# Slot attention with a routed feed-forward: order of the scores and two split products in the loop

### What does this kernel compute?

```python
Pn = rmsnorm(P, input_norm_w)
k_proj, v_proj = Pn @ Wk.T, Pn @ Wv.T
for _ in range(3):
    q_proj = rmsnorm(slots, slot_norm_w) @ Wq.T
    scores = einsum('bkd,bmd->bkm', q_proj, k_proj) * SCALE
    attn = softmax(scores, axis=-2)                 # over the 512 slots
    attn = attn / (sum(attn, axis=-1) + EPS)        # over the 32 context rows
    updates = einsum('bkm,bmd->bkd', attn, v_proj)
    r = sigmoid(xr + hr); z = sigmoid(xz + hz)      # x*: of updates, h*: of slots
    n = tanh(xn + r * hn)
    slots = (1 - z) * n + z * slots
```

### Which lines change?

The attention weights are written in two halves of the 256 columns, and the reset gate's products take each half as it comes, both batches of the first half ahead of the second. VectorE's copy of the negated maximum to the upper 64 partitions is done by ScalarE, in front of the exponential. The scores of a group are issued one place later: no longer at the end of a half (and ahead of the loop), but inside the next half, between its update and candidate products. New waits: VectorE waits for the scores' end, and ScalarE's tanh of the update gate, whose input shares a bank with them, too.

```diff
+    SLOT_HALVES = [slice(0, NH // 2), slice(NH // 2, NH)]
...
             def exps(g, t):
+                act.wait_ge(s["fmx"], t + 1)
+                nc.scalar.activation(nmax[g][KG:P, :], nmax[g][0:KG, :], ACT.Copy).then_inc(s["nmax"], 1)
                 act.wait_ge(s["nmax"], t + 1)
...
             def update(g, i, t):
                 act.wait_ge(s["zp"], k)
+                if i == 0:
+                    og, ot = (1, t) if g == 0 else (0, t + 1)
+                    if ot < ITERS:
+                        act.wait_ge(S[og]["scP"], ot + 1)
...
             def scaled_scores(g, t):
                 dve.wait_ge(s["rhoT"], t + 1)
+                dve.wait_ge(s["scP"], t + 1)
...
             def maxima(g, t):
-                dve.wait_ge(s["fmx"], t + 1)
-                v.tensor_copy(nmax[g][KG:P, :], nmax[g][0:KG, :]).then_inc(s["nmax"], 1)
...
             def attention(g, t):
-                v.scalar_tensor_tensor(out=attn[g][:, :], in0=ex[g][:, :], scalar=einv[g][:, 0:1],
-                                       in1=rhoT[g][:, :], op0=ALU.mult, op1=ALU.mult).then_inc(s["attn"], 1)
+                for cs in SLOT_HALVES:
+                    v.scalar_tensor_tensor(out=attn[g][:, cs], in0=ex[g][:, cs], scalar=einv[g][:, 0:1],
+                                           in1=rhoT[g][:, cs], op0=ALU.mult, op1=ALU.mult).then_inc(s["attn"], 1)
...
             def scores(g, t):
-                if t == 0 and g == 1:
-                    pe.wait_ge(S[0]["smax"], 1)
...
+                last.then_inc(s["scP"], 1)
...
             def attn_r(g, t):
-                pe.wait_ge(S[g]["attn"], t + 1)
-                pe.wait_ge(S[g]["hb"], BG * (t + 1))
-                for i in range(BG):
-                    attn_gate(g, i, 0, RV[i]).then_inc(S[g]["rh"], 1)
+                for k, cs in enumerate(SLOT_HALVES):
+                    pe.wait_ge(S[g]["attn"], 2 * t + k + 1)
+                    for i in range(BG):
+                        b = batch(g, i)
+                        if k == 0:
+                            pe.wait_ge(S[g]["hb"], BG * t + i + 1)
+                        for hf in range(2):
+                            p = hf * KG + i * M
+                            last = mm(RV[i][:, hf, cs], VW[b][p:p + M, 0:P], attn[g][p:p + M, cs],
+                                      start=False, stop=True, skip_group_check=True)
+                        if k == 1:
+                            last.then_inc(S[g]["rh"], 1)
...
             denominators(0, 0)
-            scores(1, 0)
             slots_z(0, 1, 0)
...
                 attn_r(g, t)
                 slots_z(g, 0, t)
                 attn_z(g, t)
+                scores(og, ot)
                 attn_n(g, t)
...
                 if t + 1 < ITERS:
-                    scores(g, t + 1)
                     mean_squares(g, t + 1)
```

More of the change, by code:

```diff
@@ L217, in slot_attention_and_switch_ffn @@
             sem(n) for n in ("cssq", "crho", "cnorm", "wtr", "wtr_c", "kv_p", "kv_c", "m_p", "m_c", "vw_p", "vw_c", "hb_set"))
-        names = ["h_ready", "sq", "ms", "msT", "mse", "rho", "rhoT", "smax", "nmax", "exp", "einv",
+        names = ["h_ready", "sq", "scP", "ms", "msT", "mse", "rho", "rhoT", "smax", "nmax", "exp", "einv",
                  "den", "denT", "denc", "deni", "rdT", "attn", "omax", "fmx", "fold",
@@ L1057, in scores @@
                     pe.wait_ge(vw_c, 1)
-                if t == 0 and g == 1:
-                    pe.wait_ge(S[0]["smax"], 1)
                 for hf, i in HS:
                     b, p = batch(g, i), hf * KG + i * M
-                    mm(sc_ps[p:p + M, :], Msc[:, b * M:(b + 1) * M], h[:, b, hf * NH:(hf + 1) * NH],
-                       start=True, stop=True)
+                    last = mm(sc_ps[p:p + M, :], Msc[:, b * M:(b + 1) * M], h[:, b, hf * NH:(hf + 1) * NH],
+                              start=True, stop=True)
+                last.then_inc(s["scP"], 1)
             def mean_squares(g, t):
```

### What did one profiled run look like?

The page is one execution under the profiler, slowest core; times in us unless marked ns, Lnnn a source line. Parts: engine busy times, 40 slices in busy tenths (PEclk is TensorE's granted clock), DMA queues, the critical chain, the costliest instruction groups (busy, mean ns, idle before and its releaser), DMA issues.

```text
span 139.5 us, 2803 instructions
## 1 busy us (share of the span) xinstructions
PE 126.0 (90%) x1055; PEld 89.1 (64%) x1055; DVE 94.7 (68%) x304; ACT 80.3 (58%) x156; POOL 33.8 (24%) x54
## 2 busy tenths in 40 slices
PE   6999989899899998998978997899999999699950
PEld 2563745564664754744834935699999899588730
DVE  2996665996996996997997899973780050053751
ACT  1668483846845765666538678761992273045440
POOL 5683802204005005005000240033000278500000
PEclk9999999999999999999999999999999999999997
DMA  3989990000000000000000000000102111102015
GB/s 103 264 237 323 389 354 30 0 0 7 0 0 0 5 0 0 0 2 5 0 0 0 0 0 0 5 0 2 42 2 73 42 38 44 34 6 75 20 55 150
DMA packets 9197, 8.05 MB, mean 58 GB/s; under 512 B 601, under 2 KB 7028, under 8 KB 9184
## 3 DMA queue, kind: packets, MB, share of 16 engines
q1 hardware_dynamic: 8492, 7.28, 16.2%
q0 software_dynamic: 256, 0.40, 1.1%
q10 hardware_dynamic: 436, 0.20, 0.5%
HBM read 6.43 MB, written 1.57 MB: 57 GB/s over the span
## 4 chain that ended last, share of the span: by engine, by line
PE 71%; DVE 12%; ACT 10%; issue 3%; DMA 2%; ACTq 0%; DVEq 0%
PE ps L1302 11%; PE ps L1288 11%; PE ps L1117 7%; PE ps L1110 6%; PE ps L1144 6%; PE ps L1136 5%; ACT r_b L420 4%; PE ps L1314 3%; PE ps L1218 3%; PE ps L1062 3%; PE ps L1181 2%; PE ps L1074 2%; DMA n_b<-in_ctx_dram 2%; PE ps L1049 2%; DVE ps L709 2%
## 5 line engine op out<-in xcount | busy, mean ns | idle before, releaser
L1288 PE MATMUL ps<-h,W_t 128*128 128x128 f32 x128 | 15.9, 279 | 0.0
L1144 PE MATMUL ps<-attn,VW 32*128 32x256 f32 x144 | 12.9, 426 | 3.3 <-DVE ps L709 2.4
L1288 PEld LDWEIGHTS ps<-h,W_t 128*128 128x128 f32 x128 | 15.0, 192 | 0.5 <-issue 0.3
L427 ACT ACTIVATE ps<-ps,half_b 128x512 f32<-128x512 f32 x12 | 7.9, 660 | 12.4 <-PE ps L1117 12.4
L1136 PE MATMUL ps<-h,whhT 128*128 128x256 f32 x48 | 13.6, 405 | 0.0
L1117 PE MATMUL ps<-h,whhT 128*128 128x256 f32 x48 | 13.3, 399 | 0.0
L344 POOL DMA_INDIRECT y_tok<-y_rows,row_of x8 | 8.5, 1057 | 17.1 <-DMA y_rows<-y_sb 15.0
L1144 PEld LDWEIGHTS ps<-attn,VW 32*128 32x128 f32 x144 | 5.6, 183 | 10.3 <-DVE ps L709 4.8
L420 ACT ACTIVATE r_b<-ps,half_b 128x512 f32<-128x512 f32 x12 | 7.6, 683 | 7.3 <-PE ps L1144 7.3
L1110 PE MATMUL ps<-h,whhT 128*128 128x256 f32 x48 | 11.7, 384 | 0.0
L1136 PEld LDWEIGHTS ps<-h,whhT 128*128 128x128 f32 x48 | 8.1, 189 | 4.7 <-DVE attn L644 1.7
(11 more groups left out here) (168 smaller groups left out, 259.0 us busy)
## 6 DMA issues: line engine op xcount, KB each, us to landing
W_t<-in_L_ffn_W_dram SPq DMA_DIRECT2D x1, 2048.0 KB, 9.1
x_tok<-in_x_dram SPq DMA_DIRECT2D x4, 256.0 KB, 3.9
out_dram<-h SPq DMA_DIRECT2D x4, 256.0 KB, 2.3
y_rows<-y_sb SPq DMA_DIRECT2D x4, 128.0 KB, 1.8
n_b<-in_L_xattn_gru_whh_dram SPq DMA_DIRECT2D x1, 192.0 KB, 4.0
n_b<-in_L_xattn_gru_wih_dram SPq DMA_DIRECT2D x1, 192.0 KB, 3.7
y_tok<-y_rows,row_of POOLq DMA_INDIRECT x8
n_b<-in_ctx_dram ACTq DMA_DIRECT2D x1, 64.0 KB, 2.9
```

Of the source, the lines that this page charges most:

```text
L427: nc.scalar.activation(HV[i], HV[i], ACT.Identity, bias=half_b[:, 2:3]).then_inc(s["hb"], 1)
L1144: last = mm(to[:, hf, :], VW[b][p:p + M, gate * P:(gate + 1) * P], attn[g][p:p + M, :], start=False, stop=True, skip_group_check=True)
L1288: last = mm(hid_bank[e][:, j * BG * CAP:(j + 1) * BG * CAP], W1_t[:, ex_, j * P:(j + 1) * P], rhs, start=True, stop=True)
```

### What were the times without the change?

| | |
|---|---|
| time, median of 3 | 141.43 us |
| profiled execution, its own time / its span | 141.26 us / 139.5 us |
| TensorE (PE) busy | 126.0 us, 90% |
| VectorE (DVE) busy | 94.7 us, 68% |
| ScalarE (ACT) busy | 80.3 us, 58% |
| GpSimd (POOL) busy | 33.8 us, 24% |
| reset, update and candidate products with attention (L1144), 32x256 | 144 matmuls, 12.9 us busy |
| products of slots, 128x256 (L1117, L1136, L1110) | 48 matmuls each, 13.3, 13.6, 11.7 us busy |
| VectorE, 128x512 (L716) | 12, mean 692 ns |
| chain that ended last | PE 71%, DVE 12%, ACT 10% |
| granted TensorE clock | 0.993 |

### What was predicted before the run?

It took the loop as bound by TensorE, about 10.0 us per half. Five halves at +0.15 (+0.75), start -0.1 and last half's reset gate -0.1 gave +0.55 us, so 142.0 us, range 140.7 to 143.2.

### Did it help?

The kernel now needs 0.53% more time.

The changed kernel takes 142.13 us (median of 37 runs, 141.62 to 144.18) against 141.46 us (37 runs) before: a ratio of 1.0053, with a 95% interval of 1.0037 to 1.0069. That is slower by about 0.7 us, 0.5%. The profiled execution took 142.04 us, with a span of 140.2 us (141.26 and 139.5 before).

The account below looks back on a forecast made before the run.

Parts of the forecast that it names:

- the 0.55 of the sum: Whole kernel: loop +0.75, start -0.1 and last half's earlier reset gate -0.1 us add up to +0.55 us.
- 5 halves x 0.15 = +0.75: In the loop: moved scores start the candidate product later, costing 0.15 us in each of five halves, +0.75 us.
- the gap: TensorE's 0.40 us idle between update and candidate products; scores need 0.57 us there, delaying the candidate product about 0.17 us.
- the transpose then ends as late as before, and it releases the update product: End of a half: split weights (some 0.66 us) keep VectorE's transpose of mean squares as late, holding the next update product.
- The copy on ScalarE comes behind the candidate's tanh, off the path: Copy of the maximum, 0.15 us on VectorE before: on ScalarE it follows the candidate's tanh and costs nothing.
- Dropping the scores there gives about 0.1 us: Ahead of the loop, where the update product waits for a VectorE transpose: no scores there gains about 0.1 us.
- Last half's earlier reset gate -0.1: Last half: the reset gate starts earlier, gaining 0.1 us.
- The case of a clearly slower kernel: Split reset product, with twice the weight loads, takes 0.2 us longer in six halves: about 143.1 us; chance of slower 0.20.
- The second idle place of TensorE, at the end of a half: End of a half: short idle as reset gate waits for attention weights, then next update product for VectorE's transpose.
- What the scores left behind: End of a half: the time freed by the scores was hidden by the weights' chain from denominators through VectorE (50.02 to 52.61).

Follow-up runs that it names:

- the later comparison on one chip: Changed kernel unchanged, timed again beside its versions with the first copy or all copies of the maximum back on VectorE: 142.21 us, ratio 1.0033 to the kernel before.

### Why the prediction hit the time, and by which wrong steps

The main cause of the slowdown that the runs show is the copy of the maximum ahead of the loop. On ScalarE it can only run behind a square, and the first exponential comes 0.35 us later. With this one copy of six put back on VectorE the kernel took 141.54 us beside 142.21 for the changed one (141.43 before; ratios 1.0006 and 1.0033, so 0.38 us). With the copy alone moved, and nothing else, it took 141.85 against 141.49 us (ratio 1.0024, 0.34 us). The prediction named 142.0 us, and 142.13 came out. That is luck: its sum forecast a loss of 0.75 us in the loop that isn't there and has no term for the copy ahead of the loop, which is. Between the first scores and the last candidate product the change costs 0.26 us, not the 0.55 of the sum; the rest of the measured 0.7 us has no shown cause. A half is one group of two batches in one iteration; the reset product and the candidate product are its first and its third product with attention.

- **"5 halves x 0.15 = +0.75" failed.** A half takes 10.01 us before and after. The prediction let the moved scores delay the candidate product by 0.15 to 0.17 us, and took the rest of the half as unchanged. The timelines have three terms. The scores delay it by 0.10 us (from update product to candidate product 2.28 us, before 2.18), and not 0.17, since they start 0.65 us behind the start of the attention product in front of them (44.98 to 45.63), before its row of 0.71 us has ended. The reset product starts 0.16 us earlier behind the candidate product (7.03 us, before 7.19). Its 16 smaller matmuls hold TensorE 0.05 us longer (0.69 us until the next group, before 0.64). The sum is 0.10 - 0.16 + 0.05 = -0.01 us. With the split undone a half took 10.09 us. So the scores do overflow the gap, as forecast, by half of what was forecast, and the split pays for it.
- **The step that failed inside this term** is "the transpose then ends as late as before, and it releases the update product". The prediction had the reset gate 0.15 us earlier, and 0.16 came; but it held this to be worth nothing, as the update product behind it would wait for VectorE's transpose of the mean squares. The update product started when TensorE was free, 0.69 us behind the reset product's start at 53.23; the transpose had ended at 53.80, 0.13 us before it. The weights were estimated at 0.66 us for the pair of halves. The pair took 0.61, and the transpose started 0.53 us behind the start of the pair, while the second half was still running. The mean squares ended at 53.25 and didn't hold it up. The Trainium skill, on the page "VectorE: DVE Perf Modes", section "The DRAIN you can't avoid", says that the VectorE operation behind another waits until the pipeline is empty, and that one that isn't held starts earlier. This trace agrees with the second, with the transpose at 53.36 and the pair ending at 53.44.
- **"The copy on ScalarE comes behind the candidate's tanh, off the path" was right for five copies and wrong for the sixth.** In the loop the exponential started later, and nothing followed. The kernel with the copy alone moved keeps 10.01 us per half. Ahead of the loop there is no tanh and no slack. Before, the exponential started 0.09 us before the square ended (18.21 against 17.67 + 0.63). After, the copy starts 0.03 us behind the square's end and takes 0.20 us, and the exponential starts 0.03 us behind it. The prediction read rows of one half in the middle, and one row ahead of the loop, and let the copy of the loop stand for all six. This missing term is +0.35 us, more than the whole 0.26 us between the marks.
- **"Dropping the scores there gives about 0.1 us" was right.** From the first exponential to the first reset product it is 4.43 us with the scores ahead of the loop, with the split too, and 4.31 without them.
- **"Last half's earlier reset gate -0.1" held by itself and was used up.** With split weights and the scores back in their old place, the fifth to the sixth reset product took 9.89 us against 10.00. In the changed kernel the last reset product also starts 0.15 us sooner behind the candidate product before it (7.04 against 7.19), but the scores (0.10) and the fifth reset product (0.05) take that back: 10.01 us. What had no term is that the split reset product of the last half is longer too (2.87 against 2.82 us to the candidate product).
- **The case of a clearly slower kernel didn't come about.** It asked for a split reset product that takes 0.2 us longer in each half; it takes 0.05.
- **The second idle place of TensorE, at the end of a half, isn't one.** Before the change its rows follow each other without a gap from the candidate product at 45.48 to the next reset product at 52.67. What the scores left behind was hidden all the same without the split: from candidate product to reset product it is 7.18 us with the split undone, and 7.19 before.

By the traces the change costs 63.22 - 62.96 = 0.26 us between the first scores and the last candidate product: +0.35 for the copy, -0.12 ahead of the loop, +0.03 in loop and last half. The 37 runs have 0.5 to 1.0 us (1.0037 to 1.0069), and the later comparison on one chip 0.2 to 0.8 (1.0012 to 1.0055), which holds 0.26. What the first measurement has above that stays open. The start of the first scores lay between 12.54 and 13.39 us in eleven traces, behind code that is equal in all, so in a pair of single profiles this scatter is larger than the effect. The length of the program is an open rival. The changed kernel reads 9 instruction packets instead of 8. The kernel before with 48 short matmuls behind its work, whose results nobody reads, also reads 9 and took 0.3 us more (1.0022, 1.0002 to 1.0042) with nothing changed between the marks. Kernels with 8 packets lost by the ratio what they lost between the marks, to 0.03 us; seven of eight comparisons with 9 packets show 0.18 to 0.49 us more than the marks, and the eighth 0.27 less.

### What carries over to other kernels?

A helper that is called in a loop and once ahead of it has two prices: read the rows of each place, and first those of the place without slack. A move that fills a gap on the busiest engine is worth nothing alone if the place that it leaves was covered by a chain on another engine. Here it needed the split of that chain's last step, the split needed it, and together they came out even. With effects under 0.5 us, compare the distance between marks inside the traces, not the starts and not the spans. Then set these distances beside the measured ratios: what the marks don't hold, here 0.2 to 0.5 us in most kernels with a longer program, is a result too.

### What did the runs show of the hardware that wasn't expected?

- **A tiny copy on ScalarE costs more than its row.** The 64x1 copy is 0.20 us on ScalarE and 0.15 on VectorE, but it delayed the exponential by 0.35 us, since the overlap of 0.09 us between square and exponential was lost too. The Trainium skill, "VectorE: DVE Perf Modes", section "The TRN2 errata — SBUF-src ops pay a fixed extra latency per instruction", has a fixed cost of 224 cycles at 1.2 GHz for a ScalarE instruction from and to SBUF; by that page the estimate for one element is 0.19 us, and this trace agrees with 0.20.
- **Halving a VectorE operation made it 0.13 us longer, and the first half came 0.14 us sooner.** 128x256 took 0.48 us, two of 128x128 took 0.61. At the last half TensorE waits for the weights in both kernels, so the rows show when they can be used: 0.54 us behind the start of the whole, 0.40 us behind the start of the pair. Before:

```profile
72.14 0.48 DVE L701 SCALAR_TENSOR_TENSOR attn<-sc,einv,rhoT 128x256 f32<-128x256 f32 x1
...
72.68 0.71 PE L1144 MATMUL ps<-attn,VW 32*128 32x256 f32 x8 [0.95 <-DVE attn L701]
```

and after:

```profile
72.86 0.61 DVE L708 SCALAR_TENSOR_TENSOR attn<-sc,einv,rhoT 128x128 f32<-128x128 f32 x2
...
73.26 0.77 PE L1163 MATMUL ps<-attn,VW 32*128 32x128 f32 x16 [0.82 <-DVE attn L708]
```

- **Twice the weight loads cost little.** The reset product with 16 loads and 128 columns held TensorE 0.69 us until the next group, against 0.64 us with 8 loads and 256 columns. Where it started 0.52 us or more behind the start of the pair of weight halves, as with the scores back in their old place (53.14 to 53.80), it was 0.66.
- **The distances inside a program repeat to 0.01 us** from execution to execution (63.22 for the changed kernel twice, 62.87 and 62.86 for the one with the first copy back and again for the one with all back), while the start of the first scores moved by up to 0.85 us.
